# Two of nine depthwise taps of the fourth layer: products with diagonal weights on TensorE in place of VectorE operations

### What does this kernel compute?

```python
out = silu(bn(einsum("bchw,oc->bohw", x, expand_w)))     # 48 -> 96 channels
out = channel_shuffle(shift_groups(out))                 # four groups, each moved by one point
dw  = bn(conv(out, dw_w, 3x3, padding 1, one filter per channel))
idb = bn(out * id_w)
out = silu(merge_bn(dw + idb))
se  = sigmoid(grouped_1x1(relu(grouped_1x1(mean(out)))))
out = silu(bn(einsum("bchw,oc->bohw", out * se, proj_w)) + x)
```

### What was edited?

Taps 0 and 1 of the fourth layer's depthwise become two products on TensorE, with 128 x 128 diagonal weights made once in the setup, summed in bank 1 (`t`). They wait until all seven strips are stored in the padded map, and from the second strip on until VectorE has read the strip before out of the bank. VectorE's first operation of a strip is now tap 2, which adds to what stands in the bank, and six more follow. The fixed orders of SyncE, TensorE, ScalarE and VectorE are laid out anew. The new semaphore `t_summed` is added to the list, and the step to TensorE's table.

```diff
--- before.py
+++ after.py
@@ -39,6 +39,8 @@
 NODE_STEPS = 4
 TABLE_STEPS = 5
 TOP_STEPS = 6
+TAPS_PE = 2
+TAPS_DVE = K - TAPS_PE
 TAIL_STEPS = 7
 COLS = 112
 PER = SW // COLS
...
@@ -137,6 +139,7 @@
     "Y": ("L2", counted(("l2_out", STRIPS))),
     "Z": ("L2", counted(("l2_add", STRIPS))),
     "e": ("L3", counted(("l3_expand", STRIPS))),
+    "t": ("L3", counted(("l3_taps", STRIPS))),
     "f": ("L3", [("l3_depthwise", K * s + k) for s in range(0, STRIPS, 2) for k in range(K)]),
     "h": ("L3", [("l3_depthwise", K * s + k) for s in range(1, STRIPS, 2) for k in range(K)]),
     "g": ("L3", counted(("l3_gate", GATE_STEPS))),
@@ -148,20 +151,21 @@
 
 ORDER = {
     "SP": (
-        "A73KH42K3I12K6I6K12I6H17K"),
+        "A73KH42K3I6K3I6K6I6K9I6H17K"),
     "PE": (
-        "eSaebeSaebeaSebeMaSbabMaSbabMaSbabMpSaTbaMTbSa2g2TbgaMSrbrTaSMrTSpbrMaSbraSrbMraSbMHaSHbHaMSp2Hb2HMa"
-        "S2Hb2Hp2HMSN2HNHMSN2TH2NTBNMSTBSN2TB2NTNTN2T3B2NTEBMSTEBNE2TETETEM3B2TEMNTBSEYTEB2NM2E2TNET3BENMTE2N"
-        "SB2TYBETENTE3BE2TETEMNMTE2NSBEYBN2T3E3BTETM2E2TBEBTENTY3BE2T2EM2ETEBTB3ETYEMETET2E2TEYTET3EYTN2Bg"),
+        "eSaebeSaSebeaSMebeaStbMtaSbtaSbtatbatbtaSbMpaSMbMaTMb2gaMTbga2TSrbrMTarSrTSpbrMaSrbrMaSbHaMSHbHaS2Hb"
+        "2HMaSp2Hb2HMaS2Hb2HpHMSNH2TNBMTNBSTM2NS2TNB2TN2T3B2NTBMSNBTE3TE3BNEMTE2NESE2TENEBYETNBMET2E3B2NE2TNE"
+        "TMBTYNEBM2T2NETE3BETNEMSE2TNETEYBEBTE2NE2T3BNETETES2TBEBTE3TM3BEYN3EMETEBTB3ETYMETET3E2TETYET3EYTN2B"
+        "g"),
     "ACT": (
-        "eaebeaebea9febeMa9hba9fbMababM9ha9fbabMpaT9fbaM9hTba2g2TbgMasbTsMasTpbMasbsasbMasbMHab2HaMp2Hb2HaM2H"
-        "b2Hp2HM2HNHNHM2TNTNHNTBNTBMN2T2NTN3T2NT4BTBEMNT2E2TETE3TEMNT4BEBTMEYNTEMNENE2TENTEMNT4B2TENBNTYETET2"
-        "E2TENMTMENT4BE2TNBNEYT3ETETM2E4B2TBENTNETY2TE2TENEM2E4B2TBE2T2ETEYEMETET2E2TEYTET3EYzT3Bg"),
+        "eaebeaebeaMebeabMa9fba9hba9fba9hb9fa9hbMpa9fMbMaTMb2gaMTbga2TsbMT2saTspbMa2sbMasbHaMb2Ha2Hb2HaMp2Hb2"
+        "HaM4HbHpHM2TNHTNBMTNBT2NM3TN3TNT4B2NBTMTE2TNETENTEN2TEMNETE4BEBNYETEMTENE2NE2TE4BTMBNTY2TNEMTENTENET"
+        "EMNE2TE4BTEYBE2NTE2TNETETETE4B2TBETE4TMTNEYNEN2EME4B2TBE2T2ETEYMETET3E2TETYET3EYzT3Bg"),
     "DVE": (
-        "ce6K8fKhKhKhKhfhKhGKhfKfhfKfhKfKfhfKhfKGhfKhfKfhKfKhfKhfKfGhKfKhfKhfKfhKfhKfGKfhfKhfKhfKfhKfKhGKhKqK"
-        "3TKg6KG2K3gKs5KsG2Ks2K4T3KqKGKs6Ks2KGs5Ks4KG3KH6KGKH4KqKHKGH3KH2KGKHqH2KGK2NH4KNT3KGK3N3K3TKNK5BGK3N"
-        "4K4TNKT4OGO2KXKO3T3BXBXB2XO3NG4TKXT2KN2OX3OXZGO4B3TXB2XO3NXKGKNKXK2O4T2OXKTK3BZBXBX3TX3OXG3NXKGK3ONX"
-        "KO4TKXKOK3BZ2BXT2XOGO2X3TKXK3OK3N5BXKOKXZKO4TNGKOKXOTXOXOTXOXO5BTOXOGXTZO4X4O3TOXO2XO2XZX4T3XZN6e"),
+        "ce14KG10KG2K3fKfKfKf3hfhfhfhKhKhKh3fKfKfKfK3hfhfhfhKh3fhfhfK3hfhfhfhfhKh3fhfGfKfKfKfKfGKqKGKGKg4KG3K"
+        "3T3gKsKG3KsKs3KGs4T2Kq4Ks2KsG4Ks5KGKH8KHG3KH4KHKG3KqKHKGH3KH3KGHq4KT2N2KNG2K3T3K3B3N2BGK4TNT5KO3B3TB"
+        "X3NOB4OGXNOXK4TKX2OXGOXTOX3NOKXKOZN4BXB3T2XOXG2KX3NKX2OG2O4TZNO4BTXBX2OXKGX3T3NKXK3ONXKX2OKXZO4B4TB2"
+        "XTKOKXKXK3TOKOKX4BKBGOK3NXKOKXKOZ4TNKOKXGOTXOXOTXOXO5BTOXGOXTZO4X3O3T2OXO2XO2XZX4T3XZN6e"),
 }
 
 
@@ -210,6 +214,7 @@
         ewd = sb("ew_difference", [C, 2 * C])
         gcw = sb("gc_own_and_pooled", [112, 2 * C])
         tap3 = sb("l3_taps", [128, K])
+        diag3 = sb("l3_tap_diagonals", [128, TAPS_PE, 128])
         tap3s = sb("l3_tap_scale", [128, 2])
         bias3 = sb("l3_bias", [128, 1])
         ident = sb("identity", [128, 128])
@@ -721,6 +726,17 @@
                 pe.matmul(bk[1][:, 0:SW], W[64:64 + C, slice(*W_AT["l3a"])], x3[:, strip(s)], start=True,
                           stop=True).then_inc(S["e_summed"], 1)
 
+            def l3_taps(s):
+                pe.wait_ge(S["e_stored"], 4 * STRIPS)
+                pe.wait_ge(S["lines_zeroed"], 4)
+                if s >= 1:
+                    pe.wait_ge(S[f"o_summed{(s - 1) % 2}"], TAPS_DVE * ((s - 1) // 2) + 1)
+                for k, dy, dx in TAPS[:TAPS_PE]:
+                    last = pe.matmul(bk[1][:, 0:SW], diag3[:, k, :],
+                                     hp3[:, ROWS * s + dy:ROWS * s + dy + ROWS, dx:dx + SIDE],
+                                     start=(k == 0), stop=(k == TAPS_PE - 1))
+                last.then_inc(S["t_summed"], 1)
+
             def l3_gate(j):
                 if j == 1:
                     pe.wait_ge(S["osum_ready"], 1)
...
@@ -930,7 +946,7 @@
             def l3_depthwise(i):
                 s, k = divmod(i, K)
                 if k == K - 1:
-                    act.wait_ge(S[f"o_summed{s % 2}"], K * (s // 2 + 1))
+                    act.wait_ge(S[f"o_summed{s % 2}"], TAPS_DVE * (s // 2 + 1))
                     if l0_runs[0]:
                         act.wait_ge(S["cat_copied"], 1)
                     act.activation(l3h[:, strip(s)], taps3[s % 2], ACT.Silu, bias=bias3[:, 0:1],
@@ -1014,6 +1030,8 @@
                 done(dve.tensor_copy(gcw[0:C, :], w("gc")[64:64 + C, :]))
                 done(dve.tensor_tensor(gcw[0:C, :], w("gc", C), gcw[0:C, :], ALU.subtract))
 
+                for j in range(TAPS_PE):
+                    done(dve.tensor_scalar(diag3[:, j, :], ident[:, :], tap3[:, j:j + 1], None, ALU.mult))
                 dve.tensor_copy(lane[:, :], lane_i[:, :])
                 done(dve.memset(diag1[:, :, :, :, :], 0.0))
                 for c in range(CHUNKS):
@@ -1228,15 +1246,17 @@
                 _, dy, dx = TAPS[k]
                 src = hp3[:, ROWS * s + dy:ROWS * s + dy + ROWS, dx:dx + SIDE]
                 acc = taps3[s % 2].rearrange("p (r c) -> p r c", r=ROWS)
-                if k == 0:
-                    dve.wait_ge(S["e_stored"], 4 * min(STRIPS, s + 2))
-                    if s <= 1:
-                        dve.wait_ge(S["lines_zeroed"], 4)
+                if k < TAPS_PE:
+                    return
+                if k == TAPS_PE:
+                    dve.wait_ge(S["t_summed"], s + 1)
                     if s >= 2:
                         dve.wait_ge(S[f"o_stored{s % 2}"], s // 2)
-                    dve.tensor_scalar(acc, src, tap3[:, 0:1], None, ALU.mult).then_inc(S[f"o_summed{s % 2}"], 1)
+                    dve.scalar_tensor_tensor(out=acc, in0=src, scalar=tap3[:, k:k + 1],
+                                             in1=bk[1][:, 0:SW].rearrange("p (r c) -> p r c", r=ROWS), op0=ALU.mult,
+                                             op1=ALU.add).then_inc(S[f"o_summed{s % 2}"], 1)
                 else:
-                    dve.wait_ge(S[f"o_summed{s % 2}"], K * (s // 2) + k)
+                    dve.wait_ge(S[f"o_summed{s % 2}"], TAPS_DVE * (s // 2) + k - TAPS_PE)
                     dve.scalar_tensor_tensor(out=acc, in0=src, scalar=tap3[:, k:k + 1], in1=acc, op0=ALU.mult,
                                              op1=ALU.add).then_inc(S[f"o_summed{s % 2}"], 1)
```

More of the change, by code:

```diff
@@ L93 @@
     "hm_ready", "fc2b_summed", "l2_out", "x3_ready",
-    "lines_zeroed", "e_summed", "e_stored", "o_summed0", "o_summed1", "o_stored0", "o_stored1", "osum_ready", "red_summed", "red_ready",
+    "lines_zeroed", "e_summed", "e_stored", "t_summed", "o_summed0", "o_summed1", "o_stored0", "o_stored1", "osum_ready", "red_summed", "red_ready",
     "exp_summed", "se_ready", "pj_ready", "y_summed", "y_pre", "y_out", "arrived",
@@ L744, in _ @@
                     "l2_nodes": l2_nodes, "l2_tables": l2_tables, "l2_gather": l2_gather, "l2_out": l2_out,
-                    "l3_expand": l3_expand, "l3_gate": l3_gate, "l3_project": l3_project}
+                    "l3_expand": l3_expand, "l3_taps": l3_taps, "l3_gate": l3_gate, "l3_project": l3_project}
             rounds(pe, "PE", does)
```

### Where does the old version spend its time?

One profiled execution on the slowest core, in us unless ns is written; L12 is line 12 of the kernel. 1 busy time (PEld: TensorE's weight loads), 2 busy tenths in 40 slices (PEclk: granted clock), 3 DMA queues, 4 the chain that ended last, 5 costly groups with the idle time before them and its releaser, 6 DMA issues.

```text
span 6458.1 us, 75847 instructions
## 1 busy us (share of the span) xinstructions
PE 5690.1 (88%) x22144; PEld 2848.3 (44%) x22144; DVE 5291.2 (82%) x11999; ACT 3602.0 (56%) x6567; POOL 3581.7 (55%) x3625
## 2 busy tenths in 40 slices
PE   3569999898999989899998989899898989999885
PEld 2224545454444545444454544445454544544342
DVE  4647998888898888889888888898888889898626
ACT  1122756657474655747465564747556474755545
POOL 0757656474756647374665747476574747656100
PEclk9659899989999898999989999999989899898887
DMA  1212222232223223222322322222232222222000
GB/s 27 63 37 63 49 65 56 48 72 45 67 45 69 51 49 70 44 67 44 71 52 51 66 47 67 51 65 51 54 66 45 67 49 66 49 58 59 14 14 17
DMA packets 266210, 340.97 MB, mean 53 GB/s; under 512 B 136480, under 2 KB 199584, under 8 KB 264096
## 3 DMA queue, kind: packets, MB, share of 16 engines
q1 hardware_dynamic: 143392, 239.06, 13.7%
q0 software_dynamic: 115200, 86.93, 9.6%
q10 hardware_dynamic: 7168, 9.64, 0.6%
HBM read 322.39 MB, written 12.95 MB: 52 GB/s over the span
## 4 chain that ended last, share of the span: by engine, by line
POOL 32%; PE 27%; issue 19%; DVE 12%; ACT 6%; DMA 4%; DVEq 0%; SPq 0%; POOLq 0%; ACTq 0%
POOL gathered_nodes L492 32%; PE ps_bank L627 7%; PE ps_bank L707 4%; PE ps_scores L558 3%; DMA gathered_nodes<-pooled_nodes,neighbours 3%; ACT l_hidden_padded L926 2%; PE ps_bank L721 2%; DVE l_tap_sums L1240 2%; PE ps_bank L526 1%; PE ps_bank L518 1%; PE ps_bank L640 1%; DVE neighbours L1103 1%; DVE layer_space L1212 1%; PE ps_l L600 1%; DVE best_scores L1100 1%
## 5 line engine op out<-in xcount | busy, mean ns | idle before, releaser
L492 POOL DMA_INDIRECT gathered_nodes<-pooled_nodes,neighbours x3600 | 3533.7, 982 | 1898.1 <-issue 1040.8
L627 PE MATMUL ps_bank<-l_hidden_padded,l_tap_diagonals 128*128 128x392 f32 (+1 forms) x3840 | 1428.0, 522 | 81.0 <-ACT l_hidden_padded L833 80.5
L707 PE MATMUL ps_bank<-one_hot,layer_space 128*96 128x288 f32 x3136 | 968.6, 433 | 119.1 <-ACT edge_space L905 57.1
L627 PEld LDWEIGHTS ps_bank<-l_hidden_padded,l_tap_diagonals 128*128 128x128 f32 x3840 | 724.4, 194 | 762.5 <-ACT l_hidden_padded L833 221.4
L843 ACT ACTIVATE layer_space<-ps_bank,bn_shift,bn_scale 128x392 f32<-128x392 f32 (+1 forms) x320 | 220.5, 689 | 1030.6 <-PE ps_bank L627 1030.6
L558 PE MATMUL ps_scores<-y_unit_augmented,x_unit_augmented 97*128 97x512 f32 (+3 forms) x1600 | 732.5, 587 | 15.7 <-DVE scores L1087 13.0
L707 PEld LDWEIGHTS ps_bank<-one_hot,layer_space 128*96 128x96 f32 x3136 | 462.8, 167 | 587.2 <-issue 323.0
L1240 DVE SCALAR_TENSOR_TENSOR l_tap_sums<-l_hidden_padded,l_taps,l_tap_sums 128x448 f32<-128x448 f32 x896 | 580.5, 676 | 4.9
L1087 DVE TENSOR_TENSOR scores<-ps_scores,rel_tile 128x784 f32<-128x784 f32 (+1 forms) x400 | 388.2, 970 | 151.7 <-PE ps_scores L558 126.5
L558 PEld LDWEIGHTS ps_scores<-y_unit_augmented,x_unit_augmented 97*128 97x128 f32 (+1 forms) x1600 | 323.3, 215 | 411.5 <-issue 311.8
L905 ACT ACTIVATE layer_space<-ps_bank,l_shift,packed_vectors 96x288 f32<-96x288 f32 x800 | 426.9, 582 | 105.3 <-PE ps_bank L707 53.5
(11 more groups left out here) (178 smaller groups left out, 8722.2 us busy)
## 6 DMA issues: line engine op xcount, KB each, us to landing
rel_tile<-rel_dram SPq DMA_DIRECT2D x384, 392.0 KB
gathered_nodes<-pooled_nodes,neighbours POOLq DMA_INDIRECT x3600
x_image<-window_index_table SPq DMA_DIRECT2D x112, 288.0 KB
x_image<-window_index_table SPq DMA_DIRECT2D x112, 216.0 KB
l_hidden<-x_dram SPq DMA_DIRECT2D x16, 588.0 KB, 6.3
x_image<-x_dram SPq DMA_DIRECT2D x16, 588.0 KB, 6.4
out_dram<-out_strip ACTq DMA_DIRECT2D x112, 84.0 KB, 2.0
rel_tile<-rel_dram SPq DMA_DIRECT2D x16, 196.0 KB
```

Of the source, the lines that this page charges most:

```text
L492: pool.indirect_dma_start(gath[t % FLIGHT][0:tile_width(t), k, :], None, ytab, bass.IndirectOffsetOnAxis(idx[0:tile_width(t), t, k:k + 1], ...
L627: last = pe.matmul(bk[2 + i % 2][:, 0:(z - a) * SIDE], diag1[:, c, m, dx, :], hp[:, c, m:m + z - a, dx:dx + SIDE], start=(m == 0 and dx == ...
L707: pe.matmul(edge_bank(q)[0:2 * C, 0:HALF * K], ba[s % 2][:, u, :], oh[e % 4][:, i * HALF:(i + 1) * HALF, :], start=True, stop=True).then_i ...
```

### How fast was the old version?

| | before |
|---|---|
| median of 3 runs | 6469.55 us (6459.47 to 6482.16) |
| profiled execution, its own time | 6459.89 us |
| span of the profiled execution | 6458.1 us |
| TensorE busy (share of the span) | 5690.1 us (88%) |
| VectorE busy | 5291.2 us (82%) |
| ScalarE busy | 3602.0 us (56%) |
| GpSimd busy | 3581.7 us (55%) |
| chain that ended last, by engine | GpSimd 32%, TensorE 27%, issue 19%, VectorE 12%, ScalarE 6%, DMA 4% |

### What was predicted before the run?

TensorE was taken to set the pace, with VectorE nearly full: 12.3 us of products per round, less VectorE's 7.9 us and some 2 us of TensorE idle, left about 2.5 us, 40 us over 16 rounds: 6510 us, range 6390 to 6590.

### Did it help?

The kernel now needs 1.7% more time.

The changed kernel takes 6585.34 us (median of 4 runs, 6541.59 to 6600.82) where the kernel before took 6467.52 us (median of 4): a ratio of 1.0172, with a 95% interval of 1.0127 to 1.0217. It is slower by about 118 us. The ratios in this text are estimates from all the runs of both kernels and not the quotients of the two medians (here 1.0182).

A forecast was written before the change was run, and what follows sets the result against it.

The forecast's parts named there:

- TensorE sets the pace where the work is added: Around the fourth layer's depthwise, TensorE was taken to set the pace: 20.00 of 20 us busy from 2880 to 2900 us.
- The size of the products: Two 448-column diagonal products per strip on TensorE: 1.76 us per strip, 12.3 us per round, 197 us in all.
- VectorE's 7.9 us come back in the later stretch where it is full: VectorE's 1.1 us less per strip, 7.9 us per round, regained later in the round as top-k steps are drawn forward.
- VectorE's 38.37 of 40 us in one later stretch: From 2920 to 2960 us, VectorE and TensorE were both read as full.
- the sum: Products' 12.3 us less VectorE's 7.9 us and some 2 us of TensorE idle: about 2.5 us per round, 40 us.
- 2 us of TensorE's idle time: Idle time of TensorE around the strips, some 2 us, which the new order was said to be able to fill.
- The way to the other side: Earlier top-k feeds gathers, TensorE's work fills idle time, half or more of VectorE's 126 us gained: about 6390 us; faster 0.32.
- the forecast range: The whole kernel's time was put at 6390 to 6590 us, around 6510 us.

### Why the prediction held in its direction and failed in its sum

The change makes the kernel slower by 118 us (ratio 1.0172, 1.0127 to 1.0217). It brings two things, the added TensorE time of two products per strip and a newly laid order of the steps, and each of them by itself costs as much as the whole change. The new order with the arithmetic of the kernel before took 1.0193 of the time before (1.0168 to 1.0217). The products in the order before, read by nothing, took 1.0186 (1.0163 to 1.0208). The two do not add, and undoing either one does not win the time back: the changed kernel without its products took 1.0252 (1.0217 to 1.0287), and the change's work in the order before took 1.0156 (1.0132 to 1.0180).

So the cause is double, and either half suffices; the runs do not single out one of them for the changed kernel. The traces show why they do not add: the products take up time in which the new order would leave TensorE idle. Over the whole execution TensorE's idle time is 769 us in the changed kernel, 898 us in the same kernel without the products, and 768 us in the kernel before. The table has the mean of the first 13 complete rounds of each profiled execution; a round begins with the fourth layer's first expansion.

| kernel | first expansion to last tap, us | on to the end of the second layer, us | TensorE records there | rest of the round, us | TensorE idle, whole execution, us |
|---|---|---|---|---|---|
| before | 84.5 | 98.3 | 301 | 190.6 | 768 |
| the change | 85.1 | 112.8 | 351 | 182.8 | 769 |
| the change without the products | 84.4 | 119.0 | 351 | 181.6 | 898 |
| the change with nine taps on VectorE | 93.2 | 108.6 | 352 | 179.2 | 805 |
| the new order with the work before | 92.8 | 111.6 | 353 | 181.0 | 920 |
| order before, products and seven taps | 90.0 | 102.8 | 319 | 190.5 | 725 |
| order before, products and nine taps | 93.7 | 98.8 | 308 | 190.6 | 730 |
| order before, seven taps | 81.4 | 100.7 | 308 | 190.7 | 744 |

In the new order the time to the last tap goes with VectorE's taps, 84 to 85 us with seven and 93 us with nine, with the products or without. The stretch behind it has some 50 TensorE records more than before in all four kernels of that order and takes 10 to 21 us longer, of which 8 to 11 us are saved in the rest. In the order before it is the products that move the last tap back, from 84.5 to 93.7 us.

- That TensorE sets the pace where the work is added, held in the order before and not in the new one. From the round's start to the end of the second layer TensorE was busy for 175.55 of 182.5 us before; with the products alone in the old order that part of a round takes 190.5 us. In the new order the products lengthen nothing, as the table shows. TensorE's busy share told that the kernel before had no room there, and the weight loads did not: they were busy for only 46.09 of 97.5 us in the stretch before the end of the second layer, where the matmuls filled 96.41 us. The Trainium skill, "Perfetto Trace Analysis", Identifying the Most-Contended Engine, holds matmul busy time for a poor measure of how close TensorE is to the roofline and asks for MFU, the share of the peak arithmetic rate, and the busy share of the weight loads in its place. For the question of room for more work in the order before, the matmul busy time was the one that the runs bore out here.
- The size of the products held: 12.3 us per round were estimated, 197 us in all; the products' rows fill 11.9 us in one round of the changed kernel and 197.0 us over its whole execution.
- The first step that failed is "VectorE's 7.9 us come back in the later stretch where it is full". The work did fall by 8.2 us per round, but nothing of that size came back. In the old order with seven taps and no products the kernel took 0.9968 of the time before (0.9944 to 0.9992): by 0.32% of 6492 us that is 21 us (5 to 36), where VectorE's busy time had fallen by 111 us (5291.2 to 5180.2 us). In the new order with products, nine taps (1.0161) and seven (1.0172) cost the same within their intervals. VectorE's 38.37 of 40 us in one later stretch said that it had little idle time there, not that what follows waits for it. With the saving the taps ended sooner in both orders (81.4 against 84.5 us without products, and 85.1 against 93.2 us in the new order with them), but what follows in the round took longer by nearly as much (2.4 us on the next stretch; 4.2 us on it and 3.6 us on the rest, the last for a cause that no run shows).
- The second step that failed is the new order, which had no cost in the sum and was even to fill 2 us of TensorE's idle time. By itself it took 1.0193 of the time before (1.0168 to 1.0217), and TensorE's idle time rose from 768 to 920 us. In a round of that run ScalarE stands for 25.9 us waiting for VectorE's taps, TensorE waits 9.8 us for ScalarE, and up to the last tap TensorE is busy for 77.9 of 93.0 us, at a granted clock of 0.86.
- The later part did get shorter (190.6 to 182.8 us on the mean), as was forecast, but not through VectorE's saving: with nine taps in the same order it was 179.2 us. The new order has moved TensorE's work ahead of the end of the second layer: 541 records in a round with the order alone, 510 before.
- The sum had 12.3 us of products per round, less 2 us of idle time on TensorE and 7.9 us from VectorE: about 2.5 us net, or 40 us (the terms as written give 2.4, and VectorE's rows 7.8). In the order before, the products alone cost 0.0186 x 6492 = 121 us, or 7.5 us in each of 16 rounds, where 10.3 us were expected; VectorE's saving was worth 1.3 us per round, where 7.9 us were expected. That leaves 100 us, and both together cost 0.0156 x 6492 = 101 us; each of these is uncertain by some 15 us. So in that order the credit for VectorE is the term that made the sum too low. In the new order, which the sum was made for, the terms stand otherwise: the order costs 125 us (0.0193 x 6484), and the products come on top of it at no cost.
- The way to the other side was that earlier top-k steps would let TensorE's added work fall into its idle time. The products did fall into idle time, but into time that the new order had itself opened, so nothing was gained.

That the time stayed within the forecast range is in part luck: it lies 5 us below the upper end, and it does so only because the two costs do not add. Slower by more than 0.3% had been given no more than a chance of 0.50. The sum of the costs, some 246 us, would have led to about 6710 us.

What the products' place is filled with when they are left out can be read from a round of that run: TensorE's waits for VectorE's taps and for the maximum over gathered nodes (6.8 us, against 1.5 us in the changed kernel), and slower products of the second layer (70.4 us against 63.8 us). Which move in the order costs most was not tried. That the taps stand in one block behind all seven expansions, as the shared bank asks, is what the waits point to, but no run here moved the taps alone.

### What carries over to other kernels?

Before moving work between two engines that are both nearly full, ask which one the next step waits for, and price both sides by themselves: add the new work with nothing reading it, and take the old work out, each in the unchanged order. Here taking 111 us of busy time off VectorE was worth 21 us. And when a change brings a newly laid order, run that order with the old arithmetic, since it can cost as much as the change. Do not expect such prices to add: here two costs of about 1.9% each came to 1.7% together, with the added work in time that the new order alone left idle.

### What did the runs show of the hardware?

With work taken off TensorE the kernel did not get faster, and TensorE's other work got slower. With the products of the changed kernel left out (1.3 us of rows in place of 11.9 us in a round) the second layer's 180 records of 392 columns filled 70.4 us instead of 63.8 us; the stretch from the last tap to the end of the second layer was granted 0.96 instead of 1.00 of 2.4 GHz, so it ran partly at 1.2 GHz. The clock fell there twice, once within a wait of TensorE of 4.0 us for the maximum over gathered nodes and once right after another of 2.8 us (0.68 granted from 2855 to 2860 us, 0.66 from 2870 to 2875 us, and 1.00 ahead of each). The Trainium skill, "TensorE: Matmul & The Clock Gate", Part 1: The HAM clock gate, says that the throttled state is the default and that activity releases it; these rows agree with that. In the changed kernel itself, rounds with and without such a fall can be compared: in the four of 13 rounds with 0.96 in that stretch the time to the end of the second layer was 203.0 to 204.4 us, in the others 194.5 to 196.1 us, and TensorE was busy in the stretch for 111.9 to 112.7 us in place of 107.8 to 107.9 us. The runs do not separate the clock's part from the waits' part.

A VectorE tap that adds to a bank in PSUM took as long as one that adds to SBUF: 675 ns and 677 ns for 128 x 448 values in float32.
